# One of 28 gather slots fetched row by row by two hardware queues

### What is the reference?

```python
# N = 3125 nodes, E = 50000 edges, 256 features, float32
xn = layernorm(x)
weighted = xn[src] * edge_weight[:, None]
num  = segment_sum(weighted, dst, N)
wsum = maximum(segment_sum(edge_weight, dst, N), 1e-8)
o = xn @ W_self.T + (num / wsum[:, None]) @ W_neigh.T + bias
x = x + o / maximum(norm(o), 1e-12)
h = layernorm(x)
for _ in range(30):
    h = h + 0.01 * tanh(h); h = h * sigmoid(h)
    h = layernorm(h) * ln_w + ln_b; h = h @ W.T + b
out = x + h
```

### What was edited?

In bodies 1 to 13 slot 13 of the ring is no longer gathered by POOL. The sync queue fetches its rows 0 to 87 and ACT its rows 88 to 127, each row by one DMA of 1 KB. The node numbers are loaded from the edge list `src` in DRAM into registers, 22 at a time on the sync queue and 20 at a time on ACT, and a register's value addresses the row. Body 0 stays as it was, so the loops of TensorE, VectorE and POOL are written out twice: once for body 0, once for the others. TensorE waits for all of these row DMAs in place of the slot's gather.

```diff
--- before.py
+++ after.py
@@ -188,6 +188,8 @@
         s_g = [sem(f"gathered_{r}") for r in range(RING)]
         s_oh = sem("onehot_ready")
         s_go = sem("gathers_go")
+        s_rows_sp = sem("direct_rows_of_sync_landed")
+        s_rows_act = sem("direct_rows_of_act_landed")
         s_win = sem("window_product")
         s_num = sem("window_added")
         s_pad = sem("padding_made")
@@ -279,8 +281,22 @@
 
             return stats[:, r, :].rearrange("p (b y) -> p b y", y=32)[:, :, row]
 
-        RUNS = [(0, BODIES, 2)]
+        RUNS = [(0, 1, 2), (1, BODIES, 2)]
+        R_DIRECT = 13
+        SP_ROWS = 88
         TRANSPOSE_AT, PRODUCT_AT, SUM_AT = (2, 9), (4, 11), (5, 12)
+
+        def fetch_rows(eng, regs, i, first, end, signal):
+
+            for a in range(first, end, len(regs)):
+                part = regs[0:min(len(regs), end - a)]
+                at = (i * RG + R_DIRECT // 2) * EG + (R_DIRECT % 2) * 128 + a
+                eng.load(part, src[bass.ds(at, len(part))].rearrange("(a k) -> a k", a=1))
+                if a == first:
+                    eng.wait_ge(s_idx, i * SEGS + (R_DIRECT // SEG + 1))
+                for k, reg in enumerate(part):
+                    node = eng.snap(reg, min_val=0, max_val=N - 1)
+                    eng.dma_start(gath[a + k:a + k + 1, R_DIRECT, :], ln1_dram[bass.ds(node, 1), :]).then_inc(signal, 16)
 
         def load_edges(eng, table, tile, s):
 
@@ -321,6 +337,11 @@
                     sp.wait_ge(s_ln1v, (g - NA + 1) * GT)
                 sp.dma_start(ln1_out[:, rows_of(g), :], work[:, rows_of(g), :]).then_inc(s_ln1w, 16)
 
+            sp.wait_ge(s_ln1w, 16 * NG)
+            regs = [sp.alloc_register(f"sync_row_{n}") for n in range(22)]
+            with sp.Fori(1, BODIES) as i:
+                fetch_rows(sp, regs, i, 0, SP_ROWS, s_rows_sp)
+
             for g in range(NG):
                 sp.wait_ge(s_res, 2 * g + 2)
                 sp.dma_start(row_blocks(out)[0:PA, rows_of(g), :], x_sb[0:PA, rows_of(g), :]).then_inc(s_out, 16)
@@ -353,15 +374,17 @@
                 nc.gpsimd.tensor_scalar(shift[:, rows], sd[:, rows], -1.0, SHIFT, ALU.mult, ALU.add).then_inc(s_rec, 1)
 
             pool.wait_ge(s_ln1w, 16 * NG)
-            with pool.Fori(0, BODIES) as i:
-                for seg in range(SEGS):
-
-                    pool.wait_ge(s_idx, i * SEGS + (seg + 1))
-                    pool.sem_inc(s_go, 1)
-                    for r in range(seg * SEG, (seg + 1) * SEG):
-                        nc.gpsimd.indirect_dma_start(
-                            out=gath[:, r, :], out_offset=None, in_=ln1_dram[:, :],
-                            in_offset=bass.IndirectOffsetOnAxis(ap=idx[:, r:r + 1], axis=0)).then_inc(s_g[r], 16)
+            for first, end, tiles in RUNS:
+                with pool.Fori(first, end) as i:
+                    for seg in range(SEGS):
+
+                        pool.wait_ge(s_idx, i * SEGS + (seg + 1))
+                        pool.sem_inc(s_go, 1)
+                        for r in range(seg * SEG, (seg + 1) * SEG):
+                            if first == 0 or r != R_DIRECT:
+                                nc.gpsimd.indirect_dma_start(
+                                    out=gath[:, r, :], out_offset=None, in_=ln1_dram[:, :],
+                                    in_offset=bass.IndirectOffsetOnAxis(ap=idx[:, r:r + 1], axis=0)).then_inc(s_g[r], 16)
 
 
             def layer_step(g):
@@ -437,13 +460,17 @@
 
 
 
-            for first, end, tiles in RUNS[0:2]:
-                act.wait_ge(s_ln1v, (NG - NA) * GT)
+            regs = [act.alloc_register(f"act_row_{n}") for n in range(20)]
+            act.wait_ge(s_ln1v, (NG - NA) * GT)
+            act.wait_ge(s_ln1w, 16 * NG)
+            for first, end in ((0, BODIES - 1), (BODIES - 1, BODIES)):
                 with act.Fori(first, end) as i:
-                    for u in range(tiles):
+                    for u in range(2):
                         nc.scalar.copy(row_slot[:, u, :], work[:, bass.ds(i * 2 + u, 1), :].rearrange("p a c -> p (a c)")).then_inc(s_row, 1)
                         act.wait_ge(s_xT, i * 2 + (u + 1))
                         nc.scalar.copy(lnT[:, u, :, :], psA[:, u, 0:KC * P].rearrange("p (k n) -> p k n", k=KC)).then_inc(s_xTe, 1)
+                    if end < BODIES:
+                        fetch_rows(act, regs, i + 1, SP_ROWS, 128, s_rows_act)
 
 
             def squares(g):
@@ -862,7 +889,11 @@
                     for j in range(RG):
                         g = i * RG + j
                         for h in range(2):
-                            pe.wait_ge(s_g[2 * j + h], i * 16 + 16)
+                            if 2 * j + h == R_DIRECT and first:
+                                pe.wait_ge(s_rows_sp, i * (16 * SP_ROWS))
+                                pe.wait_ge(s_rows_act, i * (16 * (128 - SP_ROWS)))
+                            else:
+                                pe.wait_ge(s_g[2 * j + h], i * 16 + 16)
                         pe.wait_ge(s_oh, g * 2 + 2)
                         window(j, s_win)
                         count = pe.snap(entry[2 * j + 1], min_val=1, max_val=SPAN // W)
```

### What does the profiler show before the change?

The page is one execution under the profiler, slowest core; times in us unless marked ns, Lnnn a source line. Parts: engine busy times, 40 slices in busy tenths (PEclk is TensorE's granted clock), DMA queues, the critical chain, the costliest instruction groups (busy, mean ns, idle before and its releaser), DMA issues.

```text
span 1391.0 us, 35022 instructions
## 1 busy us (share of the span) xinstructions
PE 1228.1 (88%) x12112; PEld 896.4 (64%) x12113; DVE 960.5 (69%) x1832; ACT 759.6 (55%) x1428; POOL 1106.6 (80%) x1291
## 2 busy tenths in 40 slices
PE   0778888887887787599999999999999999999997
PEld 0777777776776776456666666666666666666657
DVE  8443433333333346788888888888888888888886
ACT  4100000000000003788888888888888888888882
POOL 4777777777777772598888888888888888888896
PEclk9955555555555559799999999999999999999999
DMA  8333333333333330000000000000000000000003
GB/s 239 107 106 105 105 107 107 105 105 107 106 105 105 107 106 9 1 2 2 0 0 0 0 0 0 0 0 0 0 0 0 0 0 0 0 0 0 0 1 93
DMA packets 24244, 63.65 MB, mean 46 GB/s; under 512 B 7561, under 2 KB 9268, under 8 KB 24150
## 3 DMA queue, kind: packets, MB, share of 16 engines
q0 software_dynamic: 18816, 51.41, 12.9%
q1 hardware_dynamic: 4894, 10.72, 2.6%
q10 hardware_dynamic: 442, 0.65, 0.2%
HBM read 56.33 MB, written 6.41 MB: 45 GB/s over the span
## 4 chain that ended last, share of the span: by engine, by line
PE 62%; POOL 21%; issue 9%; DVE 5%; DMA 2%; DVEq 1%; ACT 0%; POOLq 0%; ACTq 0%
PE ps L913 32%; POOL gath L362 19%; PE ps L945 13%; PE ps L785 9%; PE ps L840 5%; PE ps L929 1%; PE ps L854 1%; DMA gath<-ln_scratch,idx 1%; DMA x_sb<-in_x_dram 1%; DVE x_sb L701 1%; POOL x_sb L381 1%; DVE y_sb L694 1%; POOL rstep L392 1%; PE ps L888 1%; DVE st L705 1%
## 5 line engine op out<-in xcount | busy, mean ns | idle before, releaser
L362 POOL DMA_INDIRECT gath<-ln_scratch,idx x392 | 372.0, 949 | 126.2 <-issue 120.1
L840 PE MATMUL ps<-onehot,gath 128*128 128x64 f32 x1568 | 338.1, 402 | 93.5 <-DVE onehot L634 68.7
L840 PEld LDWEIGHTS ps<-onehot,gath 128*128 128x128 f32 x1568 | 329.9, 314 | 111.7 <-DVE onehot L634 81.7
L397 POOL TENSOR_TENSOR gath<-work,iota_f 128x896 f16<-128x896 f32 x210 | 398.9, 1900 | 0.6 <-DVE iota_f L756 0.6
L913 PE MATMUL ps<-iota_f,w 128*128 128x448 f16 x1624 | 373.5, 352 | 0.0
L471 ACT ACTIVATE gath<-ps,bcol 128x448 f32<-128x448 f32 x406 | 254.1, 626 | 95.3 <-PE ps L913 95.3
L446 ACT COPY lnT<-ps 128x224 f32<-128x224 f32 x28 | 9.7, 346 | 456.0 <-PE ps L785 456.0
L481 ACT ACTIVATE numT<-gath,bcol 128x448 f32<-128x448 f32 x406 | 246.6, 657 | 0.0
L913 PEld LDWEIGHTS ps<-iota_f,w 128*128 128x128 f16 x1624 | 158.9, 98 | 113.5
L753 DVE TENSOR_TENSOR work<-numT,ps 128x896 f32<-128x896 f32 x210 | 224.9, 1071 | 2.8 <-PE ps L785 2.8
L392 POOL TENSOR_TENSOR rstep<-vstep,mhalf 128x4 f32<-128x4 f32 x210 | 211.9, 1009 | 18.7 <-POOL vstep L389 4.4
(11 more groups left out here) (118 smaller groups left out, 917.7 us busy)
## 6 DMA issues: line engine op xcount, KB each, us to landing
gath<-ln_scratch,idx POOLq DMA_INDIRECT x392, 2.7
ln_scratch<-work SPq DMA_DIRECT2D x7, 448.0 KB, 6.2
x_sb<-in_x_dram SPq DMA_DIRECT2D x7, 384.0 KB, 7.6
out_dram<-x_sb SPq DMA_DIRECT2D x7, 384.0 KB
x_sb<-in_x_dram ACTq DMA_DIRECT2D x7, 60.0 KB, 8.1
out_dram<-x_sb SPq DMA_DIRECT2D x7, 60.0 KB
w_raw<-in_L_gnn_W_self_dram SPq DMA_DIRECT2D x1, 256.0 KB, 11.6
w_raw<-in_L_gnn_W_neigh_dram SPq DMA_DIRECT2D x1, 256.0 KB, 11.9
```

Of the source, the lines that this page charges most:

```text
L362: nc.gpsimd.indirect_dma_start(out=gath[:, r, :], out_offset=None, in_=ln1_dram[:, :], in_offset=bass.IndirectOffsetOnAxis(ap=idx[:, r:r + ...
L397: nc.gpsimd.tensor_tensor(loT[:, g, :, :], hnT[:, g, :, :], hiT[:, g, :, :], ALU.subtract).then_inc(s_lo, 1)
L840: mm = nc.tensor.matmul(psB[:, j % 2, c * W:(c + 1) * W], rows, onehot[:, j % 2, h, :], start=(h == 0), stop=(h == 1))
```

### How fast was the old version?

| what | before |
|---|---|
| time, median of 3 | 1392.59 us (1391.55 to 1393.03) |
| the profiled execution: its time, its span | 1393.2 us, 1391.0 us |
| TensorE busy | 1228.1 us (88%) |
| POOL busy | 1106.6 us (80%) |
| VectorE busy | 960.5 us (69%) |
| ACT busy | 759.6 us (55%) |
| stretch 115 to 300 us: TensorE, POOL busy | 152.36 us, 140.02 us of 185.00 |
| granted TensorE clock in that stretch | 0.53 |

### Did it help?

Change in run time: +30.8%.

| | before | after |
|---|---|---|
| time, median | 1392.81 us (1391.55 to 1396.01) | 1822.99 us (1818.11 to 1824.08) |
| ratio, 95% interval | | 1.3075 [1.3054, 1.3096] |
| TensorE busy | 1228.1 us (88%) | 1229.2 us (67%) |
| POOL busy | 1106.6 us (80%) | 1092.2 us (60%) |

The change made the kernel slower by 430 us, which is 33.1 us in each of the 13 bodies that it touches. A body of 35.1 us became one of some 68 us. TensorE did the same work in the same busy time, and its granted clock in two bodies of the loop was 0.55 and 0.53, as before (0.53), so the clock plays no part.

The account below looks back on a forecast made before the run. The prediction took POOL to bound the kernel during the edges; 13 gathers less save 16.3 us, 14 counted, with the added rows off the path, giving 1379 us from 1392.81, range 1374 to 1430 us.

Parts of the forecast that it names:

- POOL bounds the edge loop: Edge loop: POOL's 392 gathers, busy 372.0 us with only 120.1 us issue time between, set a body of 35.1 us.
- one gather in 28 is worth 14 to 16.3 us: POOL, 13 of 14 bodies: one gather less each, 13 x 1.255 = 16.3 us, of which 14 us were counted.
- its lying wholly on the path: TensorE's waits for gathers: the 1.255 us saved is less than the 1.75 us it waits per body, so all counts.
- the sync queue's rows fit into a body of 33.9 us: Sync queue: 88 rows with register loads 31.8 us, near 34 us with register instructions and loop's return; just fits.
- a loop's return: End of the sync queue's loop: judged from VectorE's 5.64 us, 2.00 of them the load; included in near 34 us.
- The issue of a row: Sync queue: one row every 0.29 us, as its smallest loads were issued, so 88 rows take 25.5 us.
- The index load: Sync queue's register loads: at most 0.07 us each, from VectorE's 28 registers in 2.00 us; 6.3 us for 88.
- The room: Sync queue, edge loop: the added work is off the path if it fits into a body of 33.9 us.
- ACT's 40 rows: ACT, between transposes of window 9 and next body's window 2: 0.36 us a row, 14.4 us in 17 us.
- The way to a slower kernel: Sync queue: 0.45 us a row, 43 us a body, 13 x 8 us more, about 1497 us; slower given 0.32.

### Why was the prediction wrong?

The main cause of the slowdown is the sync queue: it issues its 88 rows one after the other, with index loads between them, between the slot's release and its next use, and from the first row's issue to the last this takes 61.0 to 63.0 us in the 13 bodies (61.7 in the body followed here), so that a body of 35.1 us becomes 67.8 us. Three runs show it. With the sync queue's rows left out and ACT's kept, the kernel took 1449.86 us instead of 1822.99; with ACT's rows left out and the sync queue's kept it took 1823.65. And with the index loads left out and every row kept it took 1502.41 us.

- That POOL bounds the edge loop, and that one gather in 28 is worth 14 to 16.3 us, came out: with 27 gathers and no rows at all the kernel took 1376.66 us, 15.4 us less than before, and TensorE kept up. The reason given for its lying wholly on the path did not: it was to come off the time that TensorE waits for gathers, but in 370 us that wait stayed at 18.2 us (18.4 before), while TensorE's wait for VectorE's one-hot matrix fell from 55.4 to 46.6 us; why it was that wait is not shown.
- That the sync queue's rows fit into a body of 33.9 us was the step that failed, by the size of both its terms. By its own figures they did not fit either: 31.8 us of rows and register loads and a loop's return of 3.64 us, taken from VectorE (5.64 less 2.00 for its load), are 35.4 us and not near 34. In the trace the return is not what costs: the next index load starts 0.7 us after the last row and lies in the wait for the slot. The issue of a row was put at 0.29 us, from small loads with fixed addresses. It measured 0.415 us, because a row addressed by a register brings two register instructions and their gaps; 88 rows take 36.1 us, not 25.5.
- The index load was put at no more than 0.07 us a register, 6.3 us a body, from VectorE's load of a table in SBUF, which by itself took 1.85 us for 28 registers. From DRAM 22 registers took 2.86 us in the good case, 0.13 us each, after 1.09 us for the pointer of the table, and 8.4 to 9.7 us when the batch began 8 bytes off a multiple of 16. Three loads with their pointers and gaps are 25.6 us of the path. With 24 registers instead of 22, where every batch begins on such a multiple, the kernel took 1651.19 us.
- The room was also taken too wide. The whole body was counted, but the slot is free only 4.7 us after TensorE starts on it, and the last row must be issued 1.4 us before TensorE can go on: of 33.9 us some 27.8 remain, 0.32 us a row, against 0.70 us measured ((36.1 + 25.6) / 88). By this even 88 rows at 0.415 us without any load are too many, and with the index loads left out and all rows kept the kernel was still 106 us slower than the kernel before beside it (1396.16 us).
- ACT's 40 rows were put at 14.4 us, in a room of 17 us, and took 24.2 us with their two index loads. Alone they cost 53.7 us (1449.86 against 1396.16 of the kernel before beside it), since ACT's next copy, of a tile for the product with W_self, stands behind them and TensorE waits for it, 6.7 us a body; under the sync queue's longer wait they cost nothing.
- The way to a slower kernel was named, a register from DRAM or a computed address that costs more, but it was priced at 0.45 us a row. Both costs came at once, 0.70 us in all, and gave 1823 us where the prediction had 1497 for this case.

In shares of the 430 us: the index loads of both queues account for 320.6 (1822.99 - 1502.41), of which 172 belong to the sync queue's two batches that begin 8 bytes off; the remaining 109.6 are rows that do not fit even when their indices are at hand, less the gather saved.

The page "Runtime: NRT & Kernel Launch" of the Trainium skill, in its section "Instruction fetch mechanics", puts a register load at about 200 ns a register even in bulk. The trace differs on both sides, and the measurement decides: 130 to 160 ns in a batch of 22 on a multiple of 16 bytes, 380 to 440 ns in one off it. Only with the pointer's load and the gaps counted in, 4.31 us for 22, does a good batch come near it, at 196 ns.

### What carries over to other kernels?

Work moved to an idle queue is free only if its own serial time fits between the moment its buffer comes free and the moment it is needed; that interval is shorter than the loop's body (here 27.8 of 33.9 us), and in a ring slot refilled in place no row can be fetched ahead, only its index. Price each item of such a queue in full (index load, register instructions, issue) from an instruction of the same kind and the same memory, not from a DMA with a fixed address or a table in SBUF; here the sum was 0.70 us a row against POOL's 1.255 us for 128. Where indices are loaded from DRAM in batches, let every batch start on a multiple of 16 bytes, as the batches of 24 did that saved 172 us here.

### What did the runs show of the hardware?

A load of 22 int32 values from DRAM into the sync queue's registers took 2.85 to 3.5 us over three kernels when its first value lay on a multiple of 16 bytes within the table and 8.4 to 9.7 us when it lay 8 bytes past one; the slow loads followed the address when the order of the batches was changed, and vanished with batches of 24, whose longest load took 2.97 us. Only these two positions were tried, and why the second is slow is not shown. ACT's batches of 20, which all begin on such a multiple, took 2.1 to 2.8 us. Each batch load is preceded by a load of the table's pointer, 1.09 us in the median on the sync queue, even though the table is the same every time. The issue of a row was 0.225 us on the sync queue whether ACT issued rows at the same time or not.
